# Gated cross product and 4-bit table layer: two leaf sets with four selects per unit, and weights of units 0 to 13 turned by DMA

### What does this kernel compute?

```python
def fake_quant(x, s, z):  return (clip(round(x / s + z), 0, 255) - z) * s
x = x + tanh(g_xattn) * (fake_quant(layernorm(x), ...) @ fake_quant(ctx, ...))     # (2,1024,2048)@(2,2048,2048)
idx = bit0 | bit1 << 1 | bit2 << 2 | bit3 << 3       # from qweight, 32 positions in an int32
w_l = take_along_axis(lut4, idx, axis=1)             # lut4 (2048, 16); w_l (2048 out, 2048 in)
y   = einsum('bsi,oi->bso', layernorm(x), w_l) + bias   # the 8-bit branch (norm > 64) is not reached
return x + tanh(g_ffn) * y
```

### What does the change do?

- `leaf` holds two full sets of eight leaves (units alternate), and a pair of selects that have no order between them is one instruction of 2 x 1024: three such and one of 1024 per unit.
- For units 0 to 13 no fill and no subtract runs on TensorE: ACT copies the selected row to fp16 (`high_row`), POOL subtracts that from the fp32 row into fp16 (`low_row`), and SP issues two DMA transposes of 128 x 1024 fp16 (`turn`). Units 14 and 15 go the old way. The transposed weights of four pairs of units share buffers, where each pair had its own before.
- From unit 8 on ACT makes four leaves of eight (two of eight from unit 9 on before), of unit 7 three. The places of leaves, row scalings and output steps in the orders of ACT and POOL move; the DVE orders selects and x1 adds anew.
- The scratch of dynamic DMA is set to 1024.

```diff
-SELECTS = LEAVES - 1
+SELECTS = 4
-AHEAD = 3
+SETS = 2
+BY_DMA = range(0, UNITS - 2)
-FILL_AFTER = {8: 8, 12: 9, 15: 10, 18: 11, 22: 12, 24: 13, 26: 14, 28: 15}
+FILL_AFTER = {26: 14, 28: 15}
-    return (0, 3) if n >= 9 else (0,) if n == 0 else ()
+    return (2, 4, 6, 0) if n >= 8 else (2, 4, 0) if n == 7 else (0,) if n == 0 else ()
...
-        leaf = sb("leaf", [P, LEAVES, UI], F32)
-        leaf0 = sb("leaf0", [P, AHEAD - 1, UI], F32)
+        leaf = sb("leaf", [P, SETS, LEAVES, UI], F32)
+        split = sb("split", [P, 2, 2, UI], F16)
...
+            def turn(n):
+
+                sp.wait_ge(row_hi, n + 1)
+                sp.wait_ge(row_lo, n + 1)
...
+                if n >= 8:
+                    sp.wait_ge(f_done, (n - 8) // 2 + 1)
+                for e in range(2):
+                    sp.dma_start_transpose(w_blocks(n, slice(0, 8), e), rows_of(n, e)).then_inc(w_in[n], 16)
...
+                    if a == low_after(n) and n >= SETS:
+                        low_row(n - SETS)
...
+            def low_row(n):
+
+                pool.wait_ge(row_hi, n + 1)
+                if n - 2 in BY_DMA and n > 2:
+                    pool.wait_ge(w_in[n - 2], 32)
+                G.tensor_tensor(rows_of(n, 1), leaf_of(n, 0), rows_of(n, 0), ALU.subtract).then_inc(row_lo, 1)
...
+            def high_row(n):
+
+                act.wait_ge(selected, SELECTS * (n + 1))
+                if n > 2:
+                    act.wait_ge(w_in[n - 2], 32)
+                A.activation(rows_of(n, 0), leaf_of(n, 0), ACT.Copy).then_inc(row_hi, 1)
...
-                choose(0, 1, 1, fresh=(0, 1))
+                made(0, 1, 2, 3)
+                choose(slice(0, 4, 2), slice(1, 4, 2), 1)
                 yield
-                choose(2, 1, 3, fresh=(2, 3))
+                made(4, 5, 6, 7)
+                choose(slice(4, 8, 2), slice(5, 8, 2), 1)
                 yield
-                choose(0, 2, 2, results=2)
+                dve.wait_ge(selected, before + 2)
+                choose(slice(0, 8, 4), slice(2, 8, 4), 2)
                 yield
...
+                    choose(slice(0, 1), slice(4, 5), 3)
...
-            some(12)
+            some(8)
             x1_chunk(0)
...
+                if n in BY_DMA:
+                    pe.wait_ge(w_in[n], 32)
```

More of the change, by code:

```diff
@@ L50 @@
 LAST_PARTS = (slice(0, 4), slice(4, 6), slice(6, 8))
-LAST_SELECTS = {4: 0, 6: SELECTS, 8: SELECTS + 1}
+LAST_SELECTS = {4: SELECTS, 6: 2 * SELECTS, 8: 2 * SELECTS + 1}
 EPS = 1e-5
@@ L65 @@
 QUAD = 32
-FILL_AFTER = {8: 8, 12: 9, 15: 10, 18: 11, 22: 12, 24: 13, 26: 14, 28: 15}
-SUBTRACT_AFTER = {half + 1: m for half, m in FILL_AFTER.items() if m != UNITS - 1}
+BY_DMA = range(0, UNITS - 2)
+FILL_AFTER = {26: 14, 28: 15}
+SUBTRACT_AFTER = {27: 14}
 SQUARES = tuple((t, part) for pair in PAIRS for part in range(2) for t in pair)
@@ L73, with low_after, through_pe @@
 X1_OUT_AFTER = {8: (6, 7)}
-EARLY = 12
-Y_AFTER = {6: 0, 7: 1, 9: 2, 10: 3, 12: 4, 13: 5}
+Y_AFTER = {7: 0, 8: 1, 9: 2, 10: 3, 11: 4, 13: 5}
 NSCALE = 1024.0
 BITS = 0x01010101
-LEAF_ORDER = ((0, 0), (1, 1), (3, 2), (2, 3), (5, 4), (7, 5), (6, 6), (4, 7))
+POOL_ORDER = (1, 3, 5, 7, 2, 0, 6, 4)
+FREED = {1: 1, 3: 1, 5: 2, 7: 2, 2: 3, 6: 3, 4: 4}
 def act_leaves(n):
-    return (0, 3) if n >= 9 else (0,) if n == 0 else ()
+    return (2, 4, 6, 0) if n >= 8 else (2, 4, 0) if n == 7 else (0,) if n == 0 else ()
 def pool_leaves(n):
-    return [i for i, _ in LEAF_ORDER if i not in act_leaves(n)]
+    return [i for i in POOL_ORDER if i not in act_leaves(n)]
+def low_after(n):
+    return 2 if n == 7 else 3
 def act_made(n, i):
-    return sum(len(act_leaves(m)) for m in range(n)) + act_leaves(n)[::-1].index(i) + 1
+    return sum(len(act_leaves(m)) for m in range(n)) + act_leaves(n).index(i) + 1
 def pool_made(n, i):
     return sum(len(pool_leaves(m)) for m in range(n)) + pool_leaves(n).index(i) + 1
+def through_pe(n):
+    return n - len([m for m in BY_DMA if m < n])
 class Count:
@@ L186, in build @@
         rmax = sb("rmax", [P, 4, OT], F32)
-        ro = sb("ro", [P, 2, OT], F32)
+        ro = sb("ro", [P, OT], F32)
         bia = sb("bia", [P, OT], F32)
+        bias_t = sb("bias_t", [P, OT], F32)
         acc = pb("acc", [P, 4, NC], F32)
@@ L200, in build @@
         mv1 = mk[:, 816:816 + 2 * NT].bitcast(F32).rearrange("p (t m) -> p t m", m=2)
+        square_rest = mk[:, 848:848 + NT].bitcast(F32)
         par_in, lut_in, bias_in = sem("par_in"), sem("lut_in"), sem("bias_in")
+        bias_ready = sem("bias_ready")
         qw_in = [sem(f"qw_in{g}") for g in range(2)]
@@ L219, in build @@
         ctx_scaled = sem("ctx_scaled")
+        row_hi, row_lo = sem("row_hi"), sem("row_lo")
+        w_in = {n: sem(f"w_in{n}") for n in BY_DMA}
         a_done, x1_added, x1_squared = sem("a_done"), sem("x1_added"), sem("x1_squared")
@@ L241, in w_banks, with leaf_of, rows_of @@
             return tp[:, :, :].rearrange("p v (k m) -> p (v k) m", m=P)[:, v]
-        def first_leaf(n):
-            return leaf[:, 0] if n % AHEAD == 0 else leaf0[:, n % AHEAD - 1]
+        def leaf_of(n, i):
+            return leaf[:, n % SETS, i]
+        def rows_of(n, e):
+            return first_split[:, e] if n == 0 else split[:, (n - 1) % 2, e]
         def wT(o):
-            return wT_lower[:, o] if o < OT // 2 else wT_upper[:, o - OT // 2]
+            return wT_even[:, o % 2] if o // 2 % 2 == 0 else wT_odd[:, o % 2]
         def nth(c, t):
@@ L305, in _, with store @@
                     load_ctx(c, j)
[L306 to L311, removed]
+            def store(o):
                 if o < len(Y_AFTER):
@@ L316, in _ @@
                 sp.dma_start(out[o * P:(o + 1) * P, :], o_st[:, o % 2]).then_inc(out_done[o % 2], 16)
+            def turn(n):
+                sp.wait_ge(row_hi, n + 1)
+                sp.wait_ge(row_lo, n + 1)
+                if n == 3:
+                    sp.wait_ge(w_in[0], 32)
+                if 4 <= n < 8:
+                    sp.wait_ge(a_done, nth(2, 3))
+                if n >= 8:
+                    sp.wait_ge(f_done, (n - 8) // 2 + 1)
+                for e in range(2):
+                    sp.dma_start_transpose(w_blocks(n, slice(0, 8), e), rows_of(n, e)).then_inc(w_in[n], 16)
+            for n in BY_DMA:
+                if n in (2, 7):
+                    g = 2 if n == 2 else 3
+                    sp.wait_ge(masks_made, 4 * (g - 1))
+                    sp.wait_ge(b0_ready, g - 1)
+                    load_planes(g)
+                turn(n)
+                if n - 1 in Y_AFTER:
+                    store(Y_AFTER[n - 1])
+            for o in range(Y_AFTER[LAST - 2], OT):
+                store(o)
             for s in range(2):
@@ L335, in leaf_made @@
             def leaf_made(n, i):
[L337 to L343, removed]
+                if n >= SETS and i == 0:
+                    pool.wait_ge(row_hi, n - SETS + 1)
+                    pool.wait_ge(row_lo, n - SETS + 1)
+                elif n >= SETS:
+                    pool.wait_ge(selected, SELECTS * (n - SETS) + FREED[i])
+                G.tensor_scalar(leaf_of(n, i), b0_bytes(n), lutd[:, n // 2, i:i + 1],
                                 lut[:, n // 2, 2 * i:2 * i + 1], ALU.mult, ALU.add).then_inc(pool_leaf_made, 1)
@@ L349, in leaves @@
                     leaf_made(n, i)
-                    if (n, a) == (1, 0):
-                        scale(NT - 1)
+                    if a == low_after(n) and n >= SETS:
+                        low_row(n - SETS)
+                        if n - 3 in Y_AFTER:
+                            out_add(Y_AFTER[n - 3])
                     for m in ROWS_AFTER.get((n, a), ()):
@@ L397, in _ @@
             zero_points()
-            for n in range(1, UNITS):
-                if n - 3 in Y_AFTER:
-                    out_add(Y_AFTER[n - 3])
+            leaves(1)
+            scale(NT - 1)
+            for n in range(2, UNITS):
                 leaves(n)
@@ L410, in root, with leaves @@
                 A.activation(ln[:, ROOT, t], ln[:, NEG_VAR, t], ACT.Sqrt, scale=-1.0).then_inc(root_ready, 1)
-            def leaves(n):
+            def leaves(n, which=slice(None)):
                 if n >= UNITS:
@@ L415, in leaves @@
                 act.wait_ge(b0_ready, n // 4 + 1)
[L416 to L423, removed]
+                for i in act_leaves(n)[which]:
+                    if n >= SETS and i == 0:
+                        act.wait_ge(row_lo, n - SETS + 1)
+                    elif n >= SETS:
+                        act.wait_ge(selected, SELECTS * (n - SETS) + FREED[i])
+                    A.activation(leaf_of(n, i), b0_bytes(n), ACT.Identity,
                                  bias=lut[:, n // 2, 2 * i:2 * i + 1], scale=lutd[:, n // 2, i:i + 1]).then_inc(act_leaf_made, 1)
@@ L477, in x1_square @@
                              accum_out=squares[:, part, t:t + 1]).then_inc(x1_squared, 1)
+            def high_row(n):
[3 more added lines that the diff above has]
```

(121 more changed lines are left out.)

37 lines of the change are left out of this document (7 added, 30 removed).

### What did one profiled run look like?

How to read it: one execution, slowest core, us unless ns; L and a number is a source line. 1 busy time by engine, 2 the same in 40 slices (tenths; PEclk the granted TensorE clock), 3 DMA queues, 4 the chain that set the end, 5 groups by cost and what they waited for, 6 DMA issues and landing times.

```text
span 230.1 us, 3205 instructions; the slowest of 8 cores (226.8 to 230.1 us)
## 1 busy us (share of the span) xinstructions
PE 195.2 (85%) x1122; PEld 112.7 (49%) x1122; DVE 201.6 (88%) x314; ACT 137.3 (60%) x136; POOL 162.1 (70%) x149
## 2 busy tenths in 40 slices
PE   0004979999999999987997599999999999599994
PEld 0003546454444545655894489745554545145441
DVE  3998899689998999969889999999999999797921
ACT  8438696997886935776338558453627422537230
POOL 8593099946766884699599997993979777684000
PEclk9999999999999999997999999999999999799999
DMA  4999989899999200000000101010010100000011
GB/s 70 320 336 328 340 264 286 253 249 306 336 346 290 87 4 0 3 0 3 0 3 0 45 0 48 0 46 4 0 46 0 48 0 0 12 35 29 20 46 46
DMA packets 13507, 24.45 MB, mean 106 GB/s; under 512 B 2736, under 2 KB 3760, under 8 KB 12976
## 3 DMA queue, kind: packets, MB, share of 16 engines
q1 hardware_dynamic: 13488, 24.19, 33.4%
HBM read 22.09 MB, written 2.10 MB: 105 GB/s over the span
## 4 chain that ended last, share of the span: by engine, by line
PE 39%; DVE 28%; POOL 13%; issue 11%; DMA 3%; ACT 3%; SPq 1%; DVEq 0%; POOLq 0%; ACTq 0%
PE acc L983 23%; DVE leaf L729 18%; POOL leaf L343 11%; DVE st L764 4%; DMA xs<-x 3%; PE acc L1015 3%; PE acc L1017 3%; PE acc L1016 3%; PE tp L907 3%; DVE mk L708 2%; POOL q_area L377 2%; PE tp L914 1%; PE acc L981 1%; ACT leaf L423 1%; ACT area L465 1%
## 5 line engine op out<-in xcount | busy, mean ns | idle before, releaser
L343 POOL TENSOR_SCALAR leaf<-b,lutd,lut 128x1024 f32<-128x1024 uint8 x113 | 133.9, 1195 | 27.9 <-DVE leaf L729 24.7
L729 DVE COPY_PREDICATED leaf<-mk,leaf 128x1024 f32<-128x1024 uint8 (+2 forms) x120 | 143.2, 1236 | 5.7 <-ACT leaf L423 2.8
L983 PE MATMUL acc<-area,q_area 128*128 128x512 f16 x256 | 61.9, 387 | 0.6 <-ACT area L465 0.5
L983 PEld LDWEIGHTS acc<-area,q_area 128*128 128x128 f16 x256 | 25.2, 99 | 29.9 <-issue 1.7
L465 ACT ACTIVATE area<-area,par,der 128x2048 uint8<-128x2048 f32 x16 | 33.2, 2090 | 3.5 <-DMA area<-ctx 3.5
L481 ACT ACTIVATE area<-tp 128x1024 f16<-128x1024 f32 (+2 forms) x10 | 8.5, 853 | 34.0 <-PE tp L907 34.0
L1015 PE MATMUL acc<-area 128*128 128x512 f16 x64 | 25.0, 390 | 2.7 <-ACT q_area L503 2.7
L1016 PE MATMUL acc<-area 128*128 128x512 f16 x64 | 24.8, 387 | 0.0
L1017 PE MATMUL acc<-area 128*128 128x512 f16 x64 | 24.8, 387 | 0.0
L423 ACT ACTIVATE leaf<-b,lut,lutd 128x1024 f32<-128x1024 uint8 x15 | 17.8, 1231 | 2.8 <-DVE b L695 2.8
L995 PE MATMUL acc<-area,wT_lower 128*128 128x256 f16 x64 | 18.2, 285 | 1.2 <-ACT area L515 1.2
(11 more groups left out here) (119 smaller groups left out, 255.6 us busy)
## 6 DMA issues: line engine op xcount, KB each, us to landing
area<-ctx SPq DMA_DIRECT2D x16, 1024.0 KB, 10.4
xs<-x SPq DMA_DIRECT2D x4, 1024.0 KB, 13.1
out<-q_area SPq DMA_DIRECT2D x8, 256.0 KB, 2.2
qw<-planes SPq DMA_DIRECT2D x4, 256.0 KB, 6.1
lut<-lut SPq DMA_DIRECT2D x1, 64.0 KB, 3.7
par<-par SPq DMA_DIRECT2D x1, 3.0 KB, 3.0
bia<-bias SPq DMA_DIRECT2D x1, 4.0 KB, 14.5
```

The costliest lines, as they stand in the source:

```text
L343: G.tensor_scalar(leaf[:, i] if i else first_leaf(n), b0_bytes(n), lutd[:, n // 2, i:i + 1], lut[:, n // 2, 2 * i:2 * i + 1], ALU.mult, AL ...
L729: V.copy_predicated(L[dst][:, part], mk_bytes[:, bit - 1, part], L[src][:, part]).then_inc(selected, 1)
L983: last = T.matmul(bank(c, t), q1T[:, t, k], q2[:, c % 2, k], start=k == 0, stop=k == KT - 1)
```

### What were the times without the change?

| | |
|---|---|
| time, median | 231.83 us |
| span of the profiled execution (core 5; all cores 226.8 to 230.1) | 230.1 us |
| its busy time, PE / DVE / ACT / POOL | 195.2 / 201.6 / 137.3 / 162.1 us |
| DVE: idle ahead of selects (L729), ahead of the x1 adds (L791) | 5.7 us, 6.5 us |
| PE: fp32 fills of weights (L907), 128 in all | 16.9 us busy |
| ACT: high parts (L481) and low parts (L485), one of 128 x 1024 | 1.02 us, 1.01 us |
| ACT: one leaf (L423) | 1.23 us |
| chain that ended last: PE, DVE, POOL, issue | 39%, 28%, 13%, 11% |

### What did the forecast say?

DVE was taken to bound the kernel, busy 201.6 of 230.1 us. Cheaper selects save 5 us and ended waits 6, less 1 given back at the tail: 10 us gained, 222.0 us, range 214.5 to 230.0.

### What happened to the run time?

The edit cost 2.9% of the run time.

The changed kernel takes 239.37 us (238.07 to 240.5, five executions), the kernel before 232.04 beside it: ratio 1.0291, 95% interval 1.0200 to 1.0381. The ratio goes by fast runs alone, those in which neither die was slowed against the other. The kernel is slower by about 7 us. Forecast were 222 us.

The account below looks back on a forecast made before the run.

Parts of the forecast that it names:

- Four selects gain 5 us of DVE's work: DVE's selects: three doubled and one single per unit save 0.3 us a unit, 5 us in all.
- With two full sets POOL and ACT can work a unit ahead: DVE's idle time ahead of selects and x1 adds: about half of 12.2 us ends, 6 us saved.
- Late transposes: Second layer: two transposes could take over 13 us a unit, more than DVE's 9.8, so PE waits for weights.
- DVE's last select at 208.5: Late in the run: DVE's last select was to move from 219.4 to about 208.5 us.
- 1 us given back at the end for unit 13's longer way to TensorE: Tail: unit 13 reaches PE by a copy, a subtract and two transfers, costing 1 us of the gain.
- The rival: Second layer: transposes at three times a plain store's 2.2 us hold up PE, about 240 us; chance of slower 0.13.

### Why was the prediction wrong?

It forecast 222 us against 231.8; the kernel took 239.4 against 232.0. The main cause: the new way of a unit's weights put ACT (high row) and POOL (low row) between the last select of one unit and leaf 0 of the next but one, and both work in order, behind work that waits for TensorE or for a transfer. DVE stood still for what it had gained. With ACT's order changed and a buffer of its own for the rows of unit 3, the cores near full TensorE clock went from 232.4 to 221.2 us, where the kernel before had 227.9.

The 7 us come about like this. Core 7 of the changed kernel, the one with the highest clock, against a core of the kernel before at full clock: DVE works about 5 us less, waits 5.9 us more, and the way from its last select to the end is 2.8 us longer, so the span is 230.3 us against 226.8. By the median of the cores near full clock the loss is 3.7 us (232.0 against 228.3), and cores at the lower TensorE clock end about 4 us later still (236).

- **Four selects gain 5 us of DVE's work: right.** DVE's busy time went from 201.6 to 196.8 us, the masks of two units from 10.07 to 9.70 us apart; a select of 2 x 1024 took 2475 ns.
- **"With two full sets POOL and ACT can work a unit ahead", so half of 12.2 us of waits ends: wrong, and this is the step that failed.** In place of 6 us saved, 5.9 us were added. On core 7 DVE waited 6.2 us for leaves and 6.9 for what the x1 adds need from TensorE, 13.1 together. Before, a core that kept its clock had 0.8 and 6.4 (the 12.2 are idle time on the slowest core), so hardly a wait for leaves was there to be saved. Leaf 0 of a unit now waits for high row (1.05 us) and low row (2.14) of the unit two before, which takes the same buffer; before it had three buffers and waited only for a fill of three units ago. The 3.2 us fit between two units; what did not fit was the place of the high row in ACT's order: that of unit 6 ran 8 us after its last select. With the high rows and leaf 0 moved ahead of ACT's other work the cores near full clock went from 232.4 to 224.8 us, without touching DVE.
- **Late transposes were looked for in the second layer; the wait that cost most came in the first.** Unit 0's transposes queued behind context loads, 10.4 us of issue; unit 3's high row waited 6.1 us for unit 1's, and the x1 adds after it for 5.4. All x1 adds together waited no longer than before (6.9 us against 6.4), but the wait could be had away: with a buffer of its own for unit 3 it was 1.1 to 2.9 us, and the cores near full clock went from 232.4 to 227.8.
- **DVE's last select at 208.5: wrong for this kernel.** It was at 217.4 on core 7 and 221.4 on core 0. With both waits taken out it was at 205.8 to 209.8 on the eight cores, and the one execution with no core at the lower clock took 224.2 us; but there hardly a wait is left, where the forecast counted on half of them, so the near agreement is partly chance.
- **1 us given back at the end for unit 13's longer way to TensorE: too small, it was 2.8.** From the last select to the end there are 12.9 us on core 7 (10.1 on a core before): unit 13's first matmul starts at 206.0, 8.4 us after its last select, behind high row, low row, 1.5 us of issue and 3.1 of transfer. With units 8 to 13 through TensorE again three cores had 10.0 and the others 11.3 to 12.7.
- **The rival, transposes that land in three times a plain store's 2.2 us and so hold up TensorE to 240 us: not so.** They land in 3.3 us and take SP 2.6 us for two, once per 9.7 us. TensorE did wait 8.9 us for transposed weights in the second layer of core 7, but for rows that came late: the transfers of unit 13 were issued 0.5 us after its low row. That 239.4 us were measured where this rival named 240 is chance. The Trainium skill, "Advanced Engine Details and Errata", section X-Bar Transpose (TRN2), says "TRN2 transpose DMAs are as fast as regular DMAs". Against plain copies of the same blocks (3.5 to 3.9 us) the traces agree; against a plain store of 256 KB, which landed in 2.3 us in the changed kernel, the transposes are 1.0 us slower, and there the measurement decides.
- **Left open: the clock.** Part of the cores are granted 0.81 from about 138 us on and end about 4 us later (236 against 232 in the changed kernel). It is part of the 7 us, since the slowest core counts, and the forecast had no term for it. A mean granted clock under 0.94 came on 40 of 80 cores in ten executions of the changed kernel, and on none in 18 executions of four variants that ran together, on another chip than its second five, two of which differ from it in ACT's order alone. The changed kernel was not run beside those four, so chip and kernel are not separated: beside its second set the three kernels with waits taken out had it on 36 of 120 cores, and the kernel before on 2 of 56. Short stretches at 0.81, of 3 to 15 us, show in the profiles of three of the four variants as well, and none in the kernel before or with units 8 to 13 through TensorE again. What sets it off was not found.

### What carries over to other kernels?

Doubling a buffer lets the maker work ahead only if what frees the buffer is not longer than before: follow each buffer from its last reader back to its next writer, through every engine's order of work, before counting on it. An engine that works in order passes a wait on to everything behind it, and a removed wait can show up at the next unit until the whole chain has been moved, as it did here from unit 8 to unit 9. A transfer that frees a buffer and stands behind bulk loads holds up whoever needs the buffer; a buffer of its own took the wait away here. To issue it ahead of the loads is the other way, which was not tried.

### What was not expected of the hardware?

- Issuing two transposes took SP 10.4 us while 1 MB loads were under way (6.4 us for plain copies there), and 2.6 us later on.
- TensorE's granted clock stood at 0.81 of full speed, neither 2.4 nor 1.2 GHz, for 90 us and more (a matmul of 512 columns every 0.263 us), on some cores with others of the same die at 1.00; in the kernel before no stretch of that level appears in the profiled execution. In every execution on record the two cores of a pair (0 and 1, 2 and 3, 4 and 5, 6 and 7) had a mean clock under 0.94 together or not at all.
